# Two attention layers on eight cores: eleven filler products ahead of attention 1, and scores in three PSUM tiles

## The diff under test

Ahead of attention 1, eleven filler products are issued in place of six. The half of bank_c that held the values of every second quad becomes a third tile for scores, so that all values go to the other half, and each quad's values wait until the quad before has been copied out. The scores of a head are issued up to three heads ahead of its bias instead of two, and stand behind the bias of the head that frees their tile. Scores take the tiles in turn by head number; all other uses of bank_a alternate as before. In layer 1, head 0 uses tile 1, head 1 the third tile (after the layer norm of v has been read from there) and head 2 tile 0, where the residual of image 1 lay.

```diff
@@ -73,7 +73,7 @@
 WARM = {"start": 8, ("mean", 0): 0, ("var", 0): 2, ("xn", 0): 5, ("early", 0): 2, ("rel", 0, 0): 0, ("rel", 0, 1): 0, ("aug", 0): 1,
         ("max", 0): 6,
         ("mean", 1): 0, ("var", 1): 4, ("mean", 2): 0, ("var", 2): 0, ("xn", 1): 0, ("conv", 0): 0, ("conv", 1): 0, ("ln", 0): 0, ("ln", 1): 0, ("rel", 1, 0): 2, ("rel", 1, 1): 0,
-        ("aug", 1): 6, ("max", 1): 6}
+        ("aug", 1): 11, ("max", 1): 6}
 
 
 def attention_steps(layer):
@@ -84,13 +84,14 @@
 
 
 
-    steps = [("scores", 0, 0), ("scores", 0, 1), ("scoresT", 0, 0)]
+    heads = G * NH
+    steps = [("scores", 0, 0), ("scores", 0, 1), ("scoresT", 0, 0), ("scores", 0, 2)]
     for n in range(G * PAIRS):
         i, p = divmod(n, PAIRS)
         for m in range(2):
-            if n < G * PAIRS - 1:
-                steps += [("scores", *divmod(2 * n + 2 + m, NH))]
             steps += [("bias", i, 2 * p + m)]
+            if 2 * n + 3 + m < heads:
+                steps += [("scores", *divmod(2 * n + 3 + m, NH))]
         if n < G * PAIRS - 1:
             steps += [("scoresT", *divmod(n + 1, PAIRS))]
         else:
@@ -135,7 +136,16 @@
 
 USES_B = [("rel", 0, 0), ("rel", 0, 1)] + attention_uses_b(0)
 USES_B += [("conv", 0), ("conv", 1), ("rel", 1, 0), ("rel", 1, 1)] + attention_uses_b(1)
-NUM_A = {use: n for n, use in enumerate(USES_A)}
+NUM_A = {}
+TILE_A = {}
+for use in USES_A:
+
+
+    if use[0] == "scores":
+        TILE_A[use] = (NH * use[2] + use[3] + use[1]) % 3
+    else:
+        TILE_A[use] = sum(other[0] != "scores" for other in NUM_A) % 2
+    NUM_A[use] = sum(TILE_A[other] == TILE_A[use] for other in NUM_A)
 NUM_B = {}
 TILE_B = {}
 for use in USES_B:
@@ -238,8 +248,8 @@
         input_row_set, early_full, early_taken, sum1_full, sum_read, xT_taken = sem("input_row_set"), sem("early_full"), sem("early_taken"), sem("sum1_full"), sem("sum_read"), sem("xT_taken")
         lora_made, x_read, w_ready, rel_w_ready = sem("lora_made"), sem("x_read"), sem("w_ready"), sem("rel_w_ready")
         biases_made, biases_taken, sums_padded, lora_padded, out_w_ready = sem("biases_made"), sem("biases_taken"), sem("sums_padded"), sem("lora_padded"), sem("out_w_ready")
-        a_full = [sem(f"a_full{n}") for n in range(2)]
-        a_done = [sem(f"a_done{n}") for n in range(2)]
+        a_full = [sem(f"a_full{n}") for n in range(3)]
+        a_done = [sem(f"a_done{n}") for n in range(3)]
         b_full = [sem(f"b_full{n}") for n in range(2)]
         b_done = [sem(f"b_done{n}") for n in range(2)]
         stats_ready, spread_ready, xn_ready = sem("stats_ready"), sem("spread_ready"), sem("xn_ready")
@@ -258,13 +268,13 @@
         dve_step, passed = sem("dve_step"), sem("passed")
 
         def tile_c(quad):
-            return bank_c[:, quad % 2, 0:T]
+            return bank_c[:, 0, 0:T]
 
         def quad_of(layer, i, q):
             return QUADS * (G * layer + i) + q
 
         def tile_a(use):
-            return bank_a[NUM_A[use] % 2]
+            return bank_a[TILE_A[use]] if TILE_A[use] < 2 else bank_c[:, 1]
 
         def tile_b(use):
             return bank_b[TILE_B[use]]
@@ -276,17 +286,14 @@
             return bank_c[0:CK, which, col:col + 2 * n], 2 * layer * (i0 + 1) + which + 1
 
         def a_wait_free(eng, use):
-            n = NUM_A[use]
-            if n >= 2:
-                eng.wait_ge(a_done[n % 2], n // 2)
+            if NUM_A[use] >= 1:
+                eng.wait_ge(a_done[TILE_A[use]], NUM_A[use])
 
         def a_wait_full(eng, use):
-            n = NUM_A[use]
-            eng.wait_ge(a_full[n % 2], n // 2 + 1)
+            eng.wait_ge(a_full[TILE_A[use]], NUM_A[use] + 1)
 
         def a_wait_done(eng, use):
-            n = NUM_A[use]
-            eng.wait_ge(a_done[n % 2], n // 2 + 1)
+            eng.wait_ge(a_done[TILE_A[use]], NUM_A[use] + 1)
 
         def b_wait_free(eng, use):
             n = NUM_B[use]
@@ -300,10 +307,10 @@
             eng.wait_ge(b_done[TILE_B[use]], NUM_B[use] + 1)
 
         def a_full_of(use):
-            return a_full[NUM_A[use] % 2]
+            return a_full[TILE_A[use]]
 
         def a_done_of(use):
-            return a_done[NUM_A[use] % 2]
+            return a_done[TILE_A[use]]
 
         def b_full_of(use):
             return b_full[TILE_B[use]]
@@ -514,6 +521,8 @@
                 a_wait_free(pe, use)
                 if i == 1 and n == 0:
                     pe.wait_ge(aug_loaded[1], 16 * MOVES * (layer + 1))
+                if i == 0 and n == 1 and layer:
+                    pe.wait_ge(centred_ready, 6)
                 for z in range(2):
                     ins = mm(tile_a(use)[0:HALF, z * T:(z + 1) * T], q_aug[:, n // 2, i, n % 2, z * HALF:(z + 1) * HALF],
                              k_aug[:, n // 2, i, n % 2, :], start=True, stop=True)
@@ -554,8 +563,8 @@
                     a_wait_done(pe, ("v", 0))
                     a_wait_done(pe, ("v", 1))
                     pe.wait_ge(ones_set, 1)
-                if quad >= 2:
-                    pe.wait_ge(attn_taken, quad - 1)
+                if quad >= 1:
+                    pe.wait_ge(attn_taken, quad)
                 for z in range(2):
                     for j in range(4):
                         ins = mm(tile_c(quad)[32 * j:32 * j + 32], v_aug[:, z, i, 4 * q + j, :],
```

## What the kernel has to compute

```python
x = x + L0(_gn(x), ...)      # qkv (+ low-rank terms) -> attention -> projection
x = x + L1(_gn(x), ...)      # qkv -> depthwise 3x3 -> layer norm of q, k, v -> attention -> projection
# the attention of both:
attn = einsum('bqc,bkc->bqk', q * scale, k)
attn = attn.reshape(B * nh, H, W, H, W) + rel_h[:, :, :, :, None] + rel_w[:, :, :, None, :]
attn = softmax(attn.reshape(B * nh, H * W, H * W), axis=-1)
o = attn @ v
# L1 alone: o = o + q
return o @ w_proj.T + b_proj
```

## Where the time went without the edit

| | |
|---|---|
| time, median of 3 runs | 116.12 us (116.08 to 116.86) |
| time of the profiled execution | 116.49 us |
| its span on the slowest core, core 6 | 114.3 us |
| spans of cores 0, 1, 3, 4, 7 (mean granted clock 1.000) | 112.1, 111.9, 112.1, 112.3, 112.1 us |
| spans of cores 2, 5, 6 (mean granted clock 0.985) | 113.3, 113.6, 114.3 us |
| busy on core 6 | PE 105.5, DVE 72.6, ACT 54.2, POOL 23.0 us |
| share of PE in the chain that ended last | 83% |
| L518, scores, x96 | 18.5 us busy, mean 279 ns |
| L884, maxima, x48 | 24.7 us busy, mean 553 ns |

### Profiler output for the unedited kernel

The page is one execution under the profiler, slowest core; times in us unless marked ns, Lnnn a source line. Parts: engine busy times, 40 slices in busy tenths (PEclk is TensorE's granted clock), DMA queues, the critical chain, the costliest instruction groups (busy, mean ns, idle before and its releaser), DMA issues.

```text
span 114.3 us, 2429 instructions; the slowest of 8 cores (111.9 to 114.3 us)
## 1 busy us (share of the span) xinstructions
PE 105.5 (92%) x950; PEld 89.2 (78%) x950; DVE 72.6 (64%) x193; ACT 54.2 (47%) x94; POOL 23.0 (20%) x34
## 2 busy tenths in 40 slices
PE   5998999879999999998999997999769999999990
PEld 2674599768889888786999987999369888987880
DVE  5858826658598888445400796669655499887410
ACT  4037484832656556125131257738336466656120
POOL 8990060000021022210000000330064222013100
PEclk9999999999999999999999999999995999999999
DMA  2995035568529887000000000055566300000011
GB/s 53 173 231 188 0 93 149 170 194 215 163 63 220 256 266 204 15 3 0 0 0 6 0 0 0 6 158 166 174 205 206 98 0 3 0 6 0 0 52 54
DMA packets 6950, 10.82 MB, mean 95 GB/s; under 512 B 843, under 2 KB 6109, under 8 KB 6940
## 3 DMA queue, kind: packets, MB, share of 16 engines
q1 hardware_dynamic: 6940, 10.68, 33.8%
HBM read 4.66 MB, written 0.30 MB: 43 GB/s over the span
## 4 chain that ended last, share of the span: by engine, by line
PE 83%; DVE 4%; DMA 3%; issue 3%; ACT 2%; SPq 1%; DVEq 0%
PE bank_a L518 11%; PE bank_b L540 9%; PE bank_b L506 8%; PE bank_c L561 8%; PE bank_b L529 8%; PE bank_b L718 5%; DMA lora<-in_lora 3%; PE bank_b L469 3%; PE bank_c L718 3%; PE bank_a L582 3%; PE bank_a L698 2%; PE bank_b L698 2%; PE bank_a L572 2%; PE bank_a L613 2%; PE bank_b L613 2%
## 5 line engine op out<-in xcount | busy, mean ns | idle before, releaser
L884 DVE TENSOR_REDUCE neg_max<-bank_a 98x2 fp32r<-98x392 f32 x48 | 24.7, 553 | 9.1 <-PE bank_a L518 8.8
L1084 ACT ACTIVATE probs<-bank_b 98x784 f32<-98x784 f32 x24 | 19.8, 827 | 14.7 <-PE bank_b L540 14.7
L518 PE MATMUL bank_a<-k_aug,q_aug 128*98 128x196 f32 x96 | 18.5, 279 | 2.7 <-issue 2.4
L518 PEld LDWEIGHTS bank_a<-k_aug,q_aug 128*98 128x98 f32 x96 | 12.6, 171 | 6.7 <-issue 3.9
L540 PE MATMUL bank_b<-ident_r,neg_max 98*98 98x196 f32 x96 | 17.2, 266 | 0.0
L1237 POOL TENSOR_TENSOR attn<-attn,sums 128x196 f32<-128x196 f32 x11 | 6.7, 610 | 42.9 <-DVE sums L902 42.9
L529 PE MATMUL bank_b<-q_aug,k_aug 128*98 128x196 f32 x96 | 13.4, 264 | 0.0
L540 PEld LDWEIGHTS bank_b<-ident_r,neg_max 98*98 98x98 f32 x96 | 12.8, 172 | 0.6 <-DVE neg_max L884 0.6
L529 PEld LDWEIGHTS bank_b<-q_aug,k_aug 128*98 128x98 f32 x96 | 11.3, 175 | 0.0
L561 PE MATMUL bank_c<-probs,v_aug 128*32 128x196 f32 x192 | 10.5, 336 | 0.0
L506 PE MATMUL bank_b<-full,rel_w 96*84 96x56 f32 x112 | 10.2, 256 | 0.0
(11 more groups left out here) (126 smaller groups left out, 169.8 us busy)
## 6 DMA issues: line engine op xcount, KB each, us to landing
conv_w<-in_conv_w SPq DMA_DIRECT2D x3, 771.8 KB
q_aug<-rel SPq DMA_DIRECT2D x16, 128.6 KB
q_aug<-high SPq DMA_DIRECT2D x8, 147.0 KB
k_aug<-high SPq DMA_DIRECT2D x8, 147.0 KB
q_aug<-low SPq DMA_DIRECT2D x4, 147.0 KB
k_aug<-low SPq DMA_DIRECT2D x4, 147.0 KB
w_qkv<-in_w_qkv SPq DMA_DIRECT2D x1, 432.0 KB
w_o_all<-in_w_o SPq DMA_DIRECT2D x1, 384.0 KB
```

The lines of the kernel that those rows point to most:

```text
L518: ins = mm(tile_a(use)[0:HALF, z * T:(z + 1) * T], q_aug[:, n // 2, i, n % 2, z * HALF:(z + 1) * HALF], k_aug[:, n // 2, i, n % 2, :], sta ...
L884: v.tensor_reduce(neg_max[:, i, 2 * p + m], tile_a(use)[0:HALF, 0:2 * T].rearrange("p (z t) -> p z t", z=2), AX_X, ALU.max, negate=True).t ...
L1084: s.activation(probs[0:HALF, pair % PROBS].rearrange("p m z t -> p m (z t)"), tile_b(use)[0:HALF, :, 0:2 * T], ACT.Exp).then_inc(b_done_of ...
```

## On the chip

The kernel now needs 1.2% less time.

| | before | after |
|---|---|---|
| time, median | 116.25 us (115.11 to 117.00, 13 runs) | 115.29 us (113.84 to 116.56, 13 runs) |
| profiled execution | 116.49 us | 115.19 us |
| span of its slowest core | 114.3 us (core 6) | 112.9 us (core 3) |
| cores with mean granted clock of 0.985 | 3 of 8 | none |

The ratio to the kernel before is 0.9884, with a 95% interval of 0.9849 to 0.9919: faster by 1.2%, about 1.35 us, where 2.4 us were forecast. Ratios are taken over the fast executions of each kernel, medians and spans over all of them; the medians here are 0.96 us apart.

What follows compares the result with a forecast made beforehand. The prediction took TensorE to bound core 6 from 83.65 us on, where the change acts. From 116.1 us it took 1.4 for the clock dip and 1.0 for the third tile, giving 113.7 us, range 112.8 to 114.9.

Steps and rivals of the forecast that it cites:

- Fillers keep the clock up: Ahead of attention 1: five more filler products take 1.1 us of TensorE's 1.66 us idle, delay nothing, and no dip is expected.
- Worth 1.4 us on the slowest core: Start of attention 1: no lowered clock, worth 1.2 to 1.7 us to the slowest core, entered in the sum as 1.4.
- The third tile is worth 1.0 us: In attention: scores issued a head earlier give 0.09 us in each of about 10 quads, plus attention starts; 1.0 of 1.2 counted.
- The 0.2 us at an attention's start: At each attention's start, where the first maximum is awaited with nothing to issue: some 0.2 us gained.
- the wait for the maximum: In a quad, a head's scores wait for the maximum, 0.42 us against 0.34; issued a head earlier, the maximum is ready.
- the fillers' term: Start of attention 1: the 1.4 us subtracted from 116.1 us for the clock dip that eleven fillers remove.
- The single values tile costs nothing: Between quads: ScalarE's copy of the values is done long before the next values, so one tile costs nothing.
- The strongest way to a slower time: Fillers outrun the last loads, or values tile costs 0.1 us a quad and dip stays: about 116.8 us; over 1% slower 0.02.

## Looking back

### Why the prediction was right or wrong

It forecast 113.7 us (112.8 to 114.9) and the kernel took 115.29 us. The sign was right, the size was not: 2.4 us were forecast, and the ratio to the kernel before gives 1.35 us.

**The main cause.** The change issues the first scores of image 1 (each core has two images) in attention 1 ahead of a pair's transposed scores and of a quad's values, 1.7 us sooner after the start of the attention than before (7.2 us against 8.90). The moves that bring image 1's rows land later than that: those scores began 7.8 to 8.8 us after the start of the attention, and TensorE stood still for 0.45 to 1.40 us on all eight cores. With that one product put back behind the values, and all else of the change kept, the wait is gone, the rest of the program from the start of attention 1 takes 28.64 to 28.75 us in place of 29.2 to 30.1, the cores without a dip of the clock span 111.35 us in the median in place of 112.2, and the ratio to the kernel before is 0.980 and 0.985 in two sets, where the whole change has 0.988 and 0.989 (the intervals of the first two are clear of each other, those of the second two overlap). The wait has two parts, the earlier request and the late landing: in the traced execution of the change with six fillers in place of eleven the rows landed 7.05 to 7.31 us after the start of the attention, and there the new order waited under 0.3 us on every core without a dip.

**Fillers keep the clock up: right.** With six filler products 1.4 to 1.7 us of idle stand ahead of attention 1, and the granted clock fell to 0.50 on some cores; with eleven, some 0.3 to 0.6 us stand there. Over the three kernels with six, 73 of 336 cores had this dip, over the three with eleven 5 of 320. The fillers delayed nothing: scores still found idle ahead of them. Stretches of 2 us read 1.00, 0.50 and values between them. The Trainium skill (TensorE: Matmul & The Clock Gate, the part on the HAM clock gate, What's actually happening) gives this gate two levels, 2.4 and 1.2 GHz, with none between; by that a reading such as 0.84 is a stretch that holds both, and the traces agree in that the lowest of these stretches reads 0.50.

**Worth 1.4 us on the slowest core: the price of a dip was right, what the time gets of it was not.** A dip costs 1.2 to 1.5 us on its own core. But the prediction took the cores without a dip of one profiled execution, all at or under 112.3 us, for the floor of every execution. Over 17 executions of the kernel before, the slowest core without a dip had a median of 113.1 us and the slowest of all 114.1: removing the dips can bring 1.0 us at most. In 13 further executions these were 113.0 and 114.2 us. The fillers alone brought a ratio of 0.9947, 0.6 us, where the sum has 1.4.

**The third tile is worth 1.0 us: right in the mechanism and the size, wrong in what it collides with.** From the first scores of attention 0 to those of attention 1 the mean of the eight cores fell from 58.17 to 57.74 us, by 0.4 us, and a quad takes 3.18 us where it took 3.27. The 0.2 us at an attention's start came too: the first values of attention 1 begin 4.64 to 4.67 us after its first scores, where on the cores without a dip they began after 4.83 to 4.85. From the start of attention 1 to the end the gain is 0.6 us once the wait for image 1 is away (28.7 against 29.3 us). That is the 1.0 us. In the change as made the second part turned into nothing or a loss of up to 0.8 us (29.2 to 30.1 us). The step that failed is the one from scores issued a head earlier to a gain of 1.0 us: it counted the wait for the maximum that goes, and put at nothing what else the scores wait for when they move up. The rows of image 1 were such a wait, and it measured 0.45 to 1.40 us a core. The second miss is the size of the fillers' term, 1.4 us in the sum and 0.6 us measured. With the one product put back two runs took 113.81 and 113.86 us, next to the forecast of 113.7, and that is luck: the two gains measured apart, 1.0 and 0.6 us, give an estimate of about 114.6 us, and the median of that kernel's second set was 114.66.

**The single values tile costs nothing: right.** No values product waits for ScalarE in any of the traces, and from values to values the time fell.

**The strongest way to a slower time** was sought in the fillers and in the values tile. Neither happened; the wait that did come stood in the code, as a condition on the head that starts image 1.

### What to carry to other kernels

When work is moved forward on an in-order engine, list every condition of the moved instruction, find when each was met in the trace of the kernel before, and compare that with the new time, with room for the spread of a landing. Here the rows of image 1 had landed 7.08 to 7.32 us after the start of the attention in the trace of the kernel before, the new order asks for them at about 7.2, and in four other traces they came up to 1.8 us later. The wait holds back everything that stands behind it, needed or not; here two pieces of ready work lay there. Price the slowest of eight cores by the spread over executions: a delay that strikes some of the cores is worth only the distance to the next slowest, and a stall on the path can hide it.

### What the runs showed that was not expected

- Image 1's rows land at times that differ by over 1 us. Their last move was issued at 87.69 us on core 3 of the changed kernel and landed 3.55 us later, on core 4 in the same execution 4.01 us later. The traces also hold the time at which each landing was counted, whether TensorE waited or not. The last count for image 1 came 7.03 to 7.32 us after the start of attention 1 on all 24 cores of the three traces with six fillers (the kernel before, the change with six fillers, and the same with the one product put back), and 7.68 to 9.07 us after it on all 32 cores of the four traces with eleven. The issue of that last move had ended by 5.2 to 6.3 us in all of them. So the landing is late or early for a whole execution. It goes with the number of fillers in the seven traces, but one trace of a kernel proves little here: in 4 of 23 executions of the changed kernel the median core spans 111.25 to 111.45 us, as if nothing had waited, and in 6 of 8 executions of the change with six fillers it spans 112.2 us or more, as if six fillers had not kept the rows early. What sets the landing was not tried, and whether the fillers have a part in it stays open. The Trainium skill (DMA: Bandwidth & Descriptors, the section on why a DMA increments its semaphore by 16) says that a DMA runs on up to 16 engines that finish independently, so that a wait passes with the last of them. That agrees with 21 of the 32 late cores, on which one single count came 0.79 to 1.85 us behind all others; the trace does not say from which engine.
- An idle stretch of 1.4 to 1.7 us went with a lowered clock on about a fifth of the cores (73 of 336) and not on the others, with the same program and nearly the same idle. Core 2 of the kernel before had idled 1.41 us and dipped, core 1 had idled 1.57 us and did not.
- The spread of the first stage ends in the time: cores of one execution began attention 0 between 24.4 and 26.6 us, those of another between 24.1 and 27.3, and nothing later made up for it.
